# Normalisation for two expert stages and a feed-forward, made sequence by sequence in the attention stages ahead of them

### What does this kernel compute?

```python
x = x + _L1_xattn_ref(_layernorm(x), ctx, ctx, ..., _lenS2)      # causal attention, 16 heads of 64
x = x + _L1_ffn_ref(_layernorm(x), router_w, up_w, down_w)       # 8 experts, gelu, top 4 by softmax
x = x + _L2_xattn_ref(_layernorm(x), ctx, ...)                   # self part, cross attention (8 heads), feed-forward
x = x + _L2_ffn_ref(_layernorm(x), ...)                          # Fourier mix
x = x + _L3_xattn_ref(_layernorm(x), ctx, ctx, mask, ...)        # cross attention, 16 heads
x = x + _L3_ffn_ref(_layernorm(x), ...)                          # 2 shared + 8 routed experts

def _layernorm(x, eps=1e-05):
    m = jnp.mean(x, -1); v = jnp.var(x, -1)
    return (x - m) / jnp.sqrt(v + eps)

# inside _L2_xattn_ref, after its cross attention
x = _ln(x + ca, ln2_g, ln2_b)                                    # layer norm, gain, offset
ff = jax.nn.relu(x @ lin1_w.T + lin1_b) @ lin2_w.T + lin2_b
return _ln(x + ff, ln3_g, ln3_b)

# inside _L3_ffn_ref(u): an RMS norm over the layer norm that it is given
xn = x * rsqrt(mean(x * x) + eps_rms) * g                        # g of the shared or of the routed experts
scores = sigmoid(u @ centroids); gk = top2(scores) / scores.sum()
return u + h_shared + sum(gk * routed)
```

### Which lines change?

The normalised stream and its statistics get memory that lives across the attention stage and the stage behind it. Each attention stage makes the statistics of a sequence on VectorE some steps after the sequence has been added to the stream, the power on GpSimd, and the normalisation on VectorE again a step later; for the feed-forward also gain and offset, all on VectorE. The last sequences are done at the end of the attention stage. The three stages behind lose these parts and begin with the transposes. For layer 3, the RMS norm's factor goes into one power: (var (1 + eps_rms) + eps eps_rms)^-1/2. In both expert stages ScalarE now casts one expert's weights ahead of its copies of the transposed stream and three behind them; in layer 3, VectorE makes the gates after the low halves of the second unit (they stood ahead of those of the first).

```diff
+def normed_ahead(k, tag, memory):
+    shapes = ("xn", [P, NT, P]), ("six", [P, NT, 6]), ("two", [P, NT, 2]), ("rstd", [P, NT]), ("both", [P, NT])
+    k.ahead[tag] = {n: k.sb(f"{tag}_{n}", s, F32, memory) for n, s in shapes}
...
 def stage_causal_attention(k):
...
             def _(pool):
                 for u in range(U):
...
                     ins.then_inc(nrm, 1)
+                    s, rest = divmod(u - 2 * PER * LAG - 1, PAIRS)
+                    if rest == 0 and s >= 0:
+                        next_rstd(s)
+                for s in range((U - 2 * PER * LAG - 2) // PAIRS + 1, B):
+                    next_rstd(s)
...
+                def next_stats(s):
+                    v.wait_ge(y_ev, s + 1)
+                    ln_stats(k, order, k.x[:, of(s), :], six[:, of(s), :], two[:, of(s), :], lambda ins: ins.then_inc(stats, 1))
+
+                def next_normalised(s):
+                    v.wait_ge(rs, n0 + s + 1)
+                    v.wait_ge(unit_ps, place[Q_UNIT, s, 3] + 1)
+                    normalise(nc, next_xn, k.x, two, rstd, range(s * T2, (s + 1) * T2))
...
                     for unit in plan[d]:
                         if unit[0] != Y_UNIT:
                             vector_unit(v, unit)
+                    if after_y(d):
+                        next_stats(plan[d - 1][-1][1])
+                    if d >= 3 and after_y(d - 2):
+                        next_normalised(plan[d - 3][-1][1])
                 vector_unit(v, plan[DOUBLES + LAG][-1])
+                next_stats(B - 1)
+                next_normalised(B - 1)
...
 def stage_experts(k, tag, act_fn, shared, top, bias):
...
+        GATED = 3 if bias else 1
...
             def _(pool):
                 order = Order(k, pool, "pool")
-                for j, t in enumerate(halves_of):
-                    pool.wait_ge(stats, n0 + j + 1)
-                    ins = rstd_on_pool(k, order, two[:, t, 1], rstd[:, t], NT // 2)
-                    if bias:
...
-                    ins.then_inc(rs, 1)
+                if bias:
+                    order.mark(nc.gpsimd.tensor_tensor(rstd[:], two[:, :, 1], w["eps"][:], ALU.add))
+                    lows(pool, 0)
+                    order.settle()
+                    nc.gpsimd.tensor_tensor(rstd[:], rstd[:], w["minus_half"][:], ALU.pow).then_inc(rstd_r, 1)
                 order.close()
-                for at in range(EARLY):
+                for at in range(1 if bias else 0, EARLY):
                     lows(pool, at)
...
             def _(v):
-                for half in halves_of:
-                    ln_stats(k, order, k.x[:, half, :], six[:, half, :], two[:, half, :], lambda ins: ins.then_inc(stats, 1))
                 nc.vector.memset(gate[:], 0.0)
-                for t in range(NT):
-                    if t % (NT // 2) == 0:
-                        v.wait_ge(rs, n0 + t // (NT // 2) + 1)
-                    ins = ts(xn[:, t, :], k.x[:, t, :], two[:, t, 0:1], (both if bias else rstd)[:, t:t + 1], ALU.subtract, ALU.mult)
-                    if t % T == T - 1:
-                        ins.then_inc(xn_r, 1)
+                split(v, order, 0)
                 if bias:
-                    order.mark(nc.vector.reciprocal(back[:], r2[:]))
+                    v.wait_ge(rstd_r, 1)
+                    order.mark(nc.vector.reciprocal(r2[:], both[:]))
+                    order.settle()
+                    order.mark(tt(back[:], rstd[:], r2[:], ALU.mult))
                     order.settle()
                     ts(back[:], back[:], -1.0, None, ALU.mult).then_inc(gate_r, 1)
-                split(v, order, 0)
-                gates(v, order)
+                else:
+                    gates(v, order)
                 for n, (i, e) in enumerate(UNITS):
                     low_halves(v, n)
+                    if bias and n == 1:
+                        gates(v, order)
                     if n >= 1:
                         evict(v, order, n - 1)
...
-                    if bias and n == 3:
+                    if bias and n == 5:
...
             def _(act):
-                for at in range(EARLY):
-                    highs(act, at)
+                highs(act, 0)
                 for j in range(TURNS):
                     act.wait_ge(xT_ps, j + 1)
                     nc.scalar.copy(xT[:, j, :], k.bank[XTS[j % 2]][:]).then_inc(xT_r, 1)
+                for at in range(1, EARLY):
+                    highs(act, at)
...
             def _(pe):
                 for j in range(TURNS):
-                    pe.wait_ge(xn_r, j + 1)
...
-                    if n == 1:
+                    if n == GATED:
                         pe.wait_ge(gate_r, 2)
...
 def stage_relu_ffn(k):
...
-                ln_stats(k, order, k.y, six, two, lambda ins: ins.then_inc(stats, 1))
-                v.wait_ge(rs, n0 + 1)
-                for j, g in enumerate(groups):
-                    ins = normalise(nc, t, k.y, two, rstd, range(g.start, g.stop))
...
-                        gain(nc.vector, order, t[:, g, :], vec(3), vec(4), y2[:, g, :]).then_inc(y_even, 1)
...
 def stage_cross_attention(k, tag, H, stream, norm, masked, cleared):
...
+                def next_rstd(b):
+                    pool.wait_ge(nstats, n1 + b + 1)
+                    if masked:
+                        order.mark(nc.gpsimd.tensor_scalar(nboth[:, of(b)], ntwo[:, of(b), 1], 1.0 + EPS_RMS, EPS * EPS_RMS, ALU.mult, ALU.add))
+                        order.settle()
+                        nc.gpsimd.tensor_tensor(nboth[:, of(b)], nboth[:, of(b)], w["minus_half"][:, 0:T2], ALU.pow).then_inc(nrs, 1)
+                    else:
+                        rstd_on_pool(k, order, ntwo[:, of(b), 1], nrstd[:, of(b)], T2).then_inc(nrs, 1)
...
+                    if b >= 4:
+                        next_rstd(b - 4)
+                for b in range(B - 4, B):
+                    next_rstd(b)
...
+                def next_stats(b):
+                    v.wait_ge(done, b + 1)
+                    ln_stats(k, order, stream[:, of(b), :], nsix[:, of(b), :], ntwo[:, of(b), :], lambda ins: ins.then_inc(nstats, 1))
+
+                def next_normalised(b):
+                    v.wait_ge(nrs, n1 + b + 1)
+                    if masked:
+                        normalise(nc, next_xn, stream, ntwo, nboth, range(b * T2, (b + 1) * T2))
+                    else:
+                        for t in range(T2):
+                            ins = ts(plain[:, t, :], stream[:, b * T2 + t, :], ntwo[:, b * T2 + t, 0:1], nrstd[:, b * T2 + t:b * T2 + t + 1], ALU.subtract, ALU.mult)
...
+                        order.mark(gain(nc.vector, order, plain[:], w["L2_vecs"][:, 3, :], w["L2_vecs"][:, 4, :], next_xn[:, of(b), :]))
...
+                        if h == HB - 2 and 0 <= s - 3 < B:
+                            next_stats(s - 3)
+                        if h == HB and 0 <= s - 4 < B:
+                            next_normalised(s - 4)
...
+                next_stats(B - 1)
+                next_normalised(B - 2)
+                next_normalised(B - 1)
```

More of the change, by code:

```diff
@@ L70, in __init__ @@
         self.stack, self.cleared, self.cleared_from = {}, {}, {}
-        self.w, self.raw, self.raw_in = {}, {}, {}
+        self.w, self.raw, self.raw_in, self.ahead = {}, {}, {}, {}
     def sb(self, name, shape, dt=F32, ctx=None):
@@ L148, in stage_setup @@
     k.raw["e1"], k.raw_in["e1"] = [k.sb(f"e1_raw{j}", [P, 2, 512], F32, k.layer1) for j in range(8)], k.sem("e1_raw")
+    normed_ahead(k, "e1", k.layer1)
     w["lens"], w["lens_int"] = k.sb("lens", [P, B], F32, k.layer1), k.sb("lens_int", [P, B], I32, k.layer1)
@@ L713, in stage_fourier @@
     k.raw["e3"], k.raw_in["e3"] = [k.sb(f"e3_raw{j}", [P, 2, 512], F32, k.rest) for j in range(4)], k.sem("e3_raw")
+    normed_ahead(k, "e3", k.rest)
     stacks(k, "L3", 54, 16 * L, 2, k.attention3)
@@ L846, in stage_causal_attention @@
         sb = lambda n, s, c, d=F32: [k.sb(f"ca_{n}{j}", s, d, local) for j in range(c)]
-        xnT, ctxT = one("xnT", [P, NT, P]), one("ctxT", [P, B, L])
+        ctxT = one("ctxT", [P, B, L])
+        next_xn, six, two, rstd = (k.ahead["e1"][n] for n in ("xn", "six", "two", "rstd"))
+        xnT = next_xn
         ctx_in = k.sem("ca_ctx_in")
         norm_and_transpose(k, xnT, k.x, True, (ctxT, ctx_in))
+        stats, rs, n0 = k.norms(B)
+        of = lambda s: slice(s * T2, (s + 1) * T2)
         q, kk, val, heads = (sb(n, s, 2) for n, s in (("q", [P, PAIRS, L]), ("k", [P, PAIRS, L]), ("v", [P, T2, H * D]), ("heads", [P, PAIRS, L])))
@@ L889, in _, with next_rstd @@
             def _(pool):
+                order = Order(k, pool, "pool")
+                def next_rstd(s):
+                    pool.wait_ge(stats, n0 + s + 1)
+                    rstd_on_pool(k, order, two[:, of(s), 1], rstd[:, of(s)], T2).then_inc(rs, 1)
                 for u in range(U):
@@ L896, in _ @@
                     ins.then_inc(nrm, 1)
+                    s, rest = divmod(u - 2 * PER * LAG - 1, PAIRS)
```

(47 more changed lines are left out.)

### Where does the old version spend its time?

The page is one execution under the profiler, slowest core; times in us unless marked ns, Lnnn a source line. Parts: engine busy times, 40 slices in busy tenths (PEclk is TensorE's granted clock), DMA queues, the critical chain, the costliest instruction groups (busy, mean ns, idle before and its releaser), DMA issues. The chain is left out here.

```text
span 1405.8 us, 20589 instructions
## 1 busy us (share of the span) xinstructions
PE 1103.1 (78%) x6671; PEld 810.1 (58%) x6674; DVE 1013.6 (72%) x2638; ACT 655.2 (47%) x1496; POOL 640.0 (46%) x776
## 2 busy tenths in 40 slices
PE   3673489999999689999746774645888658799997
PEld 3561256777776567888634442433455346688886
DVE  3547746666667689999875764376777379999987
ACT  1334547666666243444252552234565544354553
POOL 1211117666667567666532203632110078466664
PEclk9886779999999879999967997957999859899999
DMA  4160000000000001111115410016551011101102
GB/s 147 45 226 1 31 1 1 1 1 2 1 1 1 1 25 48 48 45 52 31 47 171 137 45 1 1 33 152 126 135 28 2 60 60 38 31 45 39 33 65
DMA packets 50972, 68.91 MB, mean 49 GB/s; under 512 B 8963, under 2 KB 33360, under 8 KB 50055
## 3 DMA queue, kind: packets, MB, share of 16 engines
q1 hardware_dynamic: 49527, 67.36, 16.4%
q10 hardware_dynamic: 1344, 0.30, 0.1%
HBM read 53.17 MB, written 14.17 MB: 48 GB/s over the span
## 5 line engine op out<-in xcount | busy, mean ns | idle before, releaser
L1238 POOL CAST e_h_high<-e_h 128x512 fp32r<-128x512 f32 x288 | 255.2, 916 | 156.1 <-ACT e_h L1413 153.1
L1304 DVE TENSOR_TENSOR e_h_low<-e_h,e_h_high 128x512 fp32r<-128x512 f32 x288 | 252.0, 932 | 21.6 <-POOL e_h_high L1238 13.6
L1413 ACT ACTIVATE e_h<-bank,w_L_b 128x512 f32<-128x512 f32 x160 | 108.7, 691 | 116.5 <-PE bank L1437 116.3
L1979 DVE TENSOR_REDUCE L_nmax<-bank 128x2 f32<-128x512 f32 x192 | 124.1, 681 | 34.8 <-PE bank L2178 34.4
L2060 ACT ACTIVATE L_prob<-bank 128x512 f32<-128x512 f32 x192 | 111.0, 601 | 79.0 <-PE bank L2194 68.1
L1022 ACT ACTIVATE ca_prob<-ca_sm,ca_mx 128x128 f32<-128x128 f32 (+1 forms) x256 | 113.6, 448 | 58.1 <-DVE ca_mx L950 58.0
L894 POOL TENSOR_SCALAR ca_prob<-ca_prob,ca_rden 128x128 f32<-128x128 f32 x128 | 77.9, 609 | 105.3 <-DVE ca_rden L960 105.3
L1413 ACT ACTIVATE e_h<-bank 128x512 f32<-128x512 f32 x128 | 76.1, 600 | 100.2 <-PE bank L1437 93.0
L895 POOL TENSOR_SCALAR ca_prob<-ca_prob,ca_rden 128x256 f32<-128x256 f32 x128 | 118.7, 928 | 0.0
L1435 PE MATMUL bank<-e_x_high,e_first_high 128*128 128x512 f32 x288 | 116.0, 403 | 1.9 <-ACT e_h L1413 1.9
L1436 PE MATMUL bank<-e_x_low,e_first_high 128*128 128x512 f32 x288 | 115.3, 400 | 0.0
(11 more groups left out here) (356 smaller groups left out, 2390.3 us busy)
## 6 DMA issues: line engine op xcount, KB each, us to landing
e_gate_row<-e_gate_rows SPq DMA_DIRECT2D x64, 256.0 KB, 3.1
L_rows_of_pairs<-L_parts SPq DMA_DIRECT2D x96, 128.0 KB, 1.8
L_qs<-L_rows_of_pairs SPq DMA_DIRECT2D x16, 384.0 KB, 5.1
L_ks<-L_rows_of_pairs SPq DMA_DIRECT2D x16, 384.0 KB, 6.6
e_raw<-in_L_W SPq DMA_DIRECT2D x20, 256.0 KB, 3.1
e_raw<-in_L_up_w SPq DMA_DIRECT2D x8, 256.0 KB, 6.2
e_raw<-in_L_down_w SPq DMA_DIRECT2D x8, 256.0 KB, 6.2
L_ctxT<-in_ctxT SPq DMA_DIRECT2D x2, 768.0 KB, 4.7
```

The lines of the kernel that those rows point to most:

```text
L1238: nc.gpsimd.tensor_copy(h_high[n % 2][:, c, :], h[n % 2][:, c, :]).then_inc(high_r, 1)
L1304: nc.vector.tensor_tensor(h_low[n % 2][:, c, :], h[n % 2][:, c, :], as_f32(h_high[n % 2][:, c, :]), ALU.subtract).then_inc(low_r, 1)
L1413: nc.scalar.activation(h[n % 2][:, c, :], k.bank[UPS[(4 * n + c) % NU]][:], act_fn, bias=w["L3_b1"][:, u:u + 1] if bias else 0.0).then_inc ...
L1979: nc.vector.tensor_reduce(nmax[s % 2][:, 2 * h:2 * h + 2], k.bank[BS[(s * H + h) % 3]][:].rearrange("p (t l) -> p t l", t=2), AX.X, ALU.ma ...
```

### How long did it take before?

| | before |
|---|---|
| median of 3 runs | 1410.99 us (1409.16 to 1416.52) |
| profiled execution | 1407.57 us, span 1405.8 us |
| busy, whole span | PE 78%, DVE 72%, ACT 47%, POOL 46% |
| causal attention, 340 to 470 us | PE 124.60 of 130.00, DVE 88.70, POOL 93.40 |
| 16-head attention, 940 to 1080 us | PE 109.04 of 140.00, DVE 103.86 |
| layer 3 experts, 1180 to 1400 us | PE 206.41 of 220.00, DVE 205.83 |
| granted TensorE clock, 490 to 500, 1120 to 1150, 1180 to 1400 us | 0.50, 0.50, 0.98 |
| chain that ended last, by engine | DVE 12%, PE 6%; its largest line DVE `e_h_low` L1304, 5% |

### What did the forecast say?

The prediction took three serial fronts, last stream addition to first dependent matmul, to bound the kernel where changed; gains of 22 us less 11 given back made 11 net, so 1400 us, between 1389 and 1411.

### Faster or slower?

Faster: a run takes 0.83% less time than it did.

| | before | changed |
|---|---|---|
| median | 1410.99 us (1408.69 to 1416.52, 5 runs) | 1399.64 us (1398.12 to 1403.01, 5 runs) |
| ratio | | 0.9917, 95% interval 0.989 to 0.9944 |
| profiled execution, span | 1407.57, 1405.8 us | 1399.64, 1397.5 us |
| busy VectorE, GpSimd | 72%, 46% | 72%, 46% |

The changed kernel is faster by 11.4 us, and the interval of the ratio is clear of 1. The profiled execution of the kernel before lies at the low end of its runs, so that the two spans differ by only 8.3 us. What was read at the three fronts ahead of the change is shown here of after: the timeline with start, duration, engine, line, operation and tiles.

A forecast was written before the change was run, and what follows sets the result against it.

The forecast's parts named there:

- gains of 22 us at the three stages behind the attentions: Stages behind the attentions: 6 us gained in layer 1, about 9 in the feed-forward, 7 counted in layer 3.
- 11 us given back in the attentions: Attentions take over the work: 4 us lost in the causal stage, 5 in the 8-head, 2 in the 16-head.
- The fronts: Behind each attention: last sequence's normalisation about 4 us, logits about 7, transposes 4; first expert matmul some 15 us behind.
- 6 and 11 were forecast: First expert matmul behind the attention: 6 us gained in layer 1, 11 in layer 3.
- 6 and 7 forecast: Expert stages: 6 us counted as gained in layer 1, only 7 in layer 3.
- 9 forecast: Feed-forward behind the 8-head attention: a gain of about 9 us.
- this step: Front of layer 1: VectorE's normalisation alone takes 11.82 us, TensorE idle for most of it; 6 us gained.
- why less arrives than the front gains: Layer 3: VectorE, busy 205.83 of 220 us, sets the end; gates only moved, later casts delay weights; 7 us counted.
- The mis-sized term: the 8-head attention: 8-head stage gets statistics, normalisation and gain, some 2.3 us for each sequence, half hidden: 5 us given back.
- 4 forecast: Causal stage: TensorE busy 124.60 of 130 us, each of VectorE's eight additions may hold up a copy: 4 us lost.
- 2 forecast: 16-head attention: 2 us given back for the added work.
- The way to the other side: All three attentions: GpSimd-slowed VectorE additions fully exposed, some 39 us against 22, time 1428 us; chance of slower 0.12.

### Why was the prediction right, and where its terms were off?

**The main cause.** The kernel got 11.4 us faster (1410.99 to 1399.64 us) because the two expert stages no longer wait for the statistics, powers and normalisation of 16 tiles before TensorE may transpose them. Before the change TensorE waited three times for VectorE's normalised tiles, 11.4 us in all in layer 1 and 16.4 us in layer 3:

```profile
487.97 2.14 PE L1470 MATMUL bank<-w_ident,e_xn 128*128 128x128 f32 x8 [6.75 <-DVE e_xn L1350]
493.96 1.11 PE L1470 MATMUL bank<-w_ident,e_xn 128*128 128x128 f32 x4 [2.33 <-DVE e_xn L1350]
498.86 1.11 PE L1470 MATMUL bank<-w_ident,e_xn 128*128 128x128 f32 x4 [2.27 <-DVE e_xn L1350]
...
1130.69 2.14 PE L1470 MATMUL bank<-w_ident,e_xn 128*128 128x128 f32 x8 [9.17 <-DVE e_xn L1350]
1139.29 1.11 PE L1470 MATMUL bank<-w_ident,e_xn 128*128 128x128 f32 x4 [4.94 <-DVE e_xn L1350]
1144.18 1.12 PE L1470 MATMUL bank<-w_ident,e_xn 128*128 128x128 f32 x4 [2.27 <-DVE e_xn L1350]
```

After it one wait of 3.3 us is left in each, for the last sequence and the barrier between the stages. With the part for layer 1 alone undone the three waits are back and the kernel took 1405.58 us, with the part for layer 3 alone undone 1404.37 us, with the part for the feed-forward alone undone 1399.39 us. So the first is worth 5.9 us, the second 4.7, the third nothing, 10.4 us in all; each figure is uncertain by 2 to 4 us. The stages of the two traces give 4.0, 6.3 and 0.2 for the same parts.

**What layer 3's part is made of** stays open. Its front, the stretch from the last addition of the attention to the first expert matmul, was 5.0 us longer than layer 1's before the change. GpSimd made a second power there, for the RMS norm: it worked 4.8 us for each half of the tiles (1124.69 to 1129.48 us for the first) where it took 2.0 in layer 1. The change folds the two powers into one and also moves ScalarE's casts; no run takes the fold or the casts alone.

**1400 us predicted, 1399.64 measured.** The sum was gains of 22 us at the three stages behind the attentions less 11 us given back in the attentions. The stages of the two traces show 24.2 less 13.7. The two sides were right in kind, and each was short by 2 to 3 us; that the number fits to 0.4 us is luck, as five runs of the changed kernel alone spread over 4.9 us.

**The fronts.** The forecast was that the first expert matmul comes 15 us behind the last addition; it came 12.8 and 12.9 us behind. The first matmul so gained 8.6 us in layer 1 and 13.5 in layer 3, where 6 and 11 were forecast, but at the ends of the stages 7.0 and 8.3 us are left (6 and 7 forecast). The feed-forward gained 8.9 (9 forecast). One reading behind this step was wrong: TensorE was said to stand idle for most of the 11.82 us of VectorE's normalisation in layer 1, but it stood idle for 5.5 of them; the longest wait, 6.75 us, lay mostly ahead of it, in statistics and power. For layer 3 the prediction said why less arrives than the front gains: VectorE sets the end, its gates (the routed experts' weights for each token) are moved and not removed, and ScalarE's later casts delay the weights that are loaded next. The trace bears out the last two. Ahead of the second unit (a unit is one expert on four tiles) ScalarE waits 2.97 us for weights that are still on their way:

```profile
1144.86 0.62 ACT L1414 CAST e_first_high<-e_raw 128x512 fp32r<-128x512 f32 x1 [2.97 <-DMA e_raw<-in_L_W]
```

VectorE stands idle for 3.84 us behind it, makes that unit's low halves (the part of a value that rounding to fp32r leaves out), and only then the gates. With the gates put back ahead of the first low halves the kernel took 1396.1 us and the expert stage was 3.3 us shorter. So the gates' late place costs 3.5 us, and the rest of the change is worth that much more than it shows.

**The mis-sized term: the 8-head attention.** The forecast was 2.3 us of VectorE's work for each sequence, half of it hidden, 5 us in all; the stage gave back 8.7 us, nearly all that the feed-forward gained. The forecast's own sum doesn't come out: half of 2.3 us for eight sequences is 9.2 us, and half of the 14 us or so that fall inside the stage (seven statistics, six normalisations) is 7. With either, the time would have been put at 1402 to 1404 us.

Nor was the half spread evenly. The stage goes in steps; in the first eight VectorE reduces the scores of one sequence each to their maxima (`L_nmax`), and two more finish the last sequences. Of the 8.7 us, 7.2 lie in the last four of the eight, where some 9 us of work were added. What follows the last maximum took as long as before (16.73 and 16.71 us) though work was added there too. Some 1.5 us lie in the first four steps, which add only one sequence's statistics and vary by 3.8 us from trace to trace. VectorE was busy for 49.96 of 70 us in that stage (760 to 830 us before), which looks like room. But one step, from its sequence's first maximum to the next's, took 10.2 us before:

```profile
821.23 0.69 DVE L1979 TENSOR_REDUCE L_nmax<-bank 128x2 f32<-128x512 f32 x1 [1.54 <-PE bank L2178]
...
831.46 0.69 DVE L1979 TENSOR_REDUCE L_nmax<-bank 128x2 f32<-128x512 f32 x1 [1.54 <-PE bank L2178]
```

and 12.2 after (824.35 to 836.56). The lines on `rf_six`, `rf_two`, `L_plain` and `rf_xn` are new there:

```profile
824.35 0.69 DVE L2024 TENSOR_REDUCE L_nmax<-bank 128x2 f32<-128x512 f32 x1 [1.44 <-PE bank L2230]
...
827.45 0.47 DVE L285 BATCH_NORM_STATS2 rf_six<-y_stream 128x6 f32<-128x128 f32 x2
827.97 0.18 DVE L289 BATCH_NORM_AGGREGATE rf_two<-rf_six 128x2 f32<-128x6 f32 x1
...
828.06 0.15 DVE L289 BATCH_NORM_AGGREGATE rf_two<-rf_six 128x2 f32<-128x6 f32 x1
828.12 0.66 DVE L2024 TENSOR_REDUCE L_nmax<-bank 128x2 f32<-128x512 f32 x1
...
830.55 0.59 DVE L1991 TENSOR_SCALAR L_plain<-y_stream,rf_two,rf_rstd 128x128 f32<-128x128 f32 x2
831.18 0.43 DVE L1533 TENSOR_TENSOR L_plain<-L_plain,w_L_vecs 128x256 f32<-128x256 f32 x1
831.64 0.42 DVE L1535 TENSOR_TENSOR rf_xn<-L_plain,w_L_vecs 128x256 f32<-128x256 f32 x1
832.10 0.69 DVE L2024 TENSOR_REDUCE L_nmax<-bank 128x2 f32<-128x512 f32 x1
...
836.56 0.69 DVE L2024 TENSOR_REDUCE L_nmax<-bank 128x2 f32<-128x512 f32 x1 [1.44 <-PE bank L2230]
```

From 827.45 to 828.12 and from 830.55 to 832.10 the next reduction waits behind them, 2.2 us, and 2.0 us of that are in the step's length. VectorE's waits in the step hardly changed, 2.2 us before and 2.0 after, most of them the one of the first reduction on TensorE (1.54 and 1.44). So its idle time there was mainly a wait at the turn of the steps, and work in the middle of a step doesn't fall into it. With the normalisations moved to the last two steps, the four busy steps got 4.8 us of their 7.2 back; 2.3 us were lost again at the end of the stage, and the kernel took 1395.52 us.

**The other two attentions.** The causal stage gave back 3.0 us (4 forecast) though TensorE is busy there for 124.6 of 130 us, the 16-head stage 2.0 (2 forecast; in single traces with the added work the stage is 1.0 to 3.4 us longer than before).

**The way to the other side** was that GpSimd slows VectorE's added work and that all of it is exposed, 39 us. The slowing didn't come: a tile's normalisation took a median of 0.495 us in the causal stage and 0.338 us in the 16-head stage. At the fronts before it took mostly 0.34 us for the first eight tiles and 1.2 to 1.3 us for the other eight, which ran beside GpSimd's low halves of the weights. The exposure did come in part, in the busy steps of the 8-head stage.

### What carries over to other kernels?

Work that stands between two stages is worth moving into the stage in front by what the stage behind gains at its end, less what the stage in front gives back: 7.0 less 3.0 and 8.3 less 2.0 us paid, 8.9 less 8.7 didn't. Count the gain at that end and not at the first matmul (13.5 us here became 8.3). Before counting on an engine's idle share in the stage in front, look where in its period it idles: in a stage with 29% of idle time on VectorE, four busy steps hid some 2 of 9 us. When work is pulled out ahead of a stage, look at what now idles there first: the gates of layer 3 had a better place in the very gap that the change opened.

### What did the runs show of the hardware?

VectorE and GpSimd slowed each other where both worked on SBUF operands. An operation of the gates on two 128x1024 operands took 1.23 us before, beside an idle GpSimd:

```profile
504.21 1.23 DVE L1262 TENSOR_TENSOR e_xn<-e_val 128x1024 f32<-128x1024 f32 x1 [0.37 <-ACT e_val L1401]
```

In the changed kernel ScalarE casts three experts' weights behind its copies, so GpSimd's low halves of the weights fall into the same time, and both are slowed: the gates' operations took up to 2.30 us, and GpSimd's up to 2.28 us for the 1.27 that they take alone.

```profile
499.75 1.29 POOL L1250 TENSOR_TENSOR e_first_low<-e_raw,e_first_high 128x512 fp32r<-128x512 f32 x1
...
500.99 2.28 POOL L1250 TENSOR_TENSOR e_second_low<-e_raw,e_second_high 128x512 fp32r<-128x512 f32 x1
...
502.05 2.30 DVE L1293 TENSOR_TENSOR e_xn<-e_val 128x1024 f32<-128x1024 f32 x1
...
503.23 2.25 POOL L1250 TENSOR_TENSOR e_first_low<-e_raw,e_first_high 128x512 fp32r<-128x512 f32 x1
...
504.38 2.17 DVE L1295 TENSOR_TENSOR e_xn<-e_xn,w_prefix 128x1024 f32<-128x1024 f32 x1
```

This is why layer 1's first matmul came 8.6 us earlier and its first low half only 5.1: the gates stand ahead of it on VectorE, and from their first operation to their last they took 13.0 us, and 9.6 before. The Trainium skill, in SBUF — State Buffer, section "Who interferes with whom", says that a VectorE instruction with two inputs in SBUF contends with a GpSimd instruction that reads SBUF. It calls the pair of ports that the two share "an exclusive lock". The trace agrees nearly: 2.2 to 2.3 us is 0.2 to 0.3 us under the 2.5 us of one operation of each in turn (1.23 + 1.27).

GpSimd's power cost by its length: 0.70 us for 2 columns, 1.01 for 4, 1.64 for 8 and 2.91 for 16. So eight small powers, made sequence by sequence, cost more in sum (5.6 us), but only the last sequence's 0.70 us stands in the front.
